# Attention: the denominators' sums of two pairs added up before TensorE reads them

## The diff under test

The sums of two pairs are added up into the even buffer of the first: heads 0 and 1 by GpSimd, heads 2 and 3 by VectorE (`add_two`). `bottoms` then runs once for two pairs, 160 times instead of 320. There are five even buffers instead of three; `att_out` has one buffer instead of two to make room, and the end of a step's work comes one pair later. `packed_weight` and `packed_later` get two buffers. In each slot TensorE takes the score tile ahead of the side tiles, where it was behind them.

```diff
-EVENS, ODDS = 3, 3
+EVENS, ODDS = 5, 3
...
-        if p >= 2:
-            spots[2 * HG + 1].append(use("sum", max(s for s in range(steps) if starts[s] <= p - 2), p - 2))
+        if p >= 4 and p % 2 == 0:
+            spots[2 * HG + 1].append(use("sum", max(s for s in range(steps) if starts[s] <= p - 4), p // 2 - 2))
...
-        att_out = sb("att_out", [P, 2, 2, CH], F32R)
+        att_out = sb("att_out", [P, 2, CH], F32R)
...
         # gpsimd
+            def add_two(p):
+
+                w0 = slot(p, 0)[4]
+                one, other = probs_buffer(p - 1, 0), probs_buffer(p, 0)
+                pool.wait_ge(pair_summed, 2 * p + 1)
+                pool.tensor_tensor(probs[:, one, 0:2, w0:CH], probs[:, one, 0:2, w0:CH], probs[:, other, 0:2, w0:CH],
+                                   ALU.add).then_inc(two_summed[0], 1)
...
                 if p:
                     add_pair(p - 1)
+                if p and p % 2 == 0:
+                    add_two(p - 1)
...
         # vector
+            def add_two(p):
+
+                w0 = slot(p, 0)[4]
+                one, other = probs_buffer(p - 1, 0), probs_buffer(p, 0)
+                dve.wait_ge(pair_summed, 2 * p + 2)
+                nc.vector.tensor_tensor(probs[:, one, 2:4, w0:CH], probs[:, one, 2:4, w0:CH], probs[:, other, 2:4, w0:CH],
+                                        ALU.add).then_inc(two_summed[1], 1)
...
             for p in range(PAIRS):
                 for s in ended(p, 2):
                     read_top(s)
+                if p >= 4 and p % 2 == 0:
+                    add_two(p - 3)
...
         # scalar
                 if h == 0 and half == 0 and p >= EVENS:
-                    act.wait_ge(side_ready, SUMS[p - EVENS].number + 1)
+                    if p % 2:
+                        act.wait_ge(side_ready, SUMS[(p - EVENS) // 2].number + 1)
+                    else:
+                        for part in two_summed:
+                            act.wait_ge(part, (p - EVENS) // 2 + 1)
...
         # tensor
-                p = u.tile
+                p = 2 * u.tile
                 w0 = slot(p, 0)[4]
                 wait_bank(u)
-                pe.wait_ge(pair_summed, 2 * p + 2)
+                for part in two_summed:
+                    pe.wait_ge(part, u.tile + 1)
...
                 for q in range(2 * HG):
+                    take_scores(p, q // HG, q % HG)
                     for u in plan[p][q]:
                         use_side(u)
-                    take_scores(p, q // HG, q % HG)
```

More of the change, by code:

```diff
@@ L419, in side_plan @@
         spots[2 * HG] += [use("spread", s) for s in first] + [use("behind", s) for s in second]
-        if p >= 2:
-            spots[2 * HG + 1].append(use("sum", max(s for s in range(steps) if starts[s] <= p - 2), p - 2))
+        if p >= 4 and p % 2 == 0:
+            spots[2 * HG + 1].append(use("sum", max(s for s in range(steps) if starts[s] <= p - 4), p // 2 - 2))
         plan.append(spots)
-    plan.append([[use("sum", steps - 1, p)] for p in (pairs - 2, pairs - 1)])
+    plan.append([[use("sum", steps - 1, pairs // 2 - n)] for n in (2, 1)])
     assert turned == steps
@@ L489, in attend @@
         packed = sb("packed", [P, CH // DH])
-        packed_weight = sb("packed_weight", [P, CH // DH])
-        packed_later = sb("packed_later", [P, CH // DH])
+        packed_weight = sb("packed_weight", [P, 2, CH // DH])
+        packed_later = sb("packed_later", [P, 2, CH // DH])
         packed_sum = sb("packed_sum", [P, CH // DH])
@@ L518, in attend @@
         scores_ready, probs_ready, probs_selected = sem("scores_ready"), sem("probs_ready"), sem("probs_selected")
-        tops_done, pair_summed = sem("tops_done"), sem("pair_summed")
+        tops_done, pair_summed, two_summed = sem("tops_done"), sem("pair_summed"), [sem(f"two_summed{n}") for n in range(2)]
         side_ready, side_read, weight0_ready = sem("side_ready"), sem("side_read"), sem("weight0_ready")
         neg_max_ready, nm_hi_ready, nm_stored = sem("neg_max_ready"), sem("nm_hi_ready"), sem("nm_stored")
-        weight_packed, packed_later_ready = sem("weight_packed"), sem("packed_later_ready")
+        weight_packed, packed_later_ready = [sem(f"weight_packed{p}") for p in range(2)], sem("packed_later_ready")
         top_read, bottom_read, packed_loaded = sem("top_read"), sem("bottom_read"), sem("packed_loaded")
@@ L526, in attend @@
         att_ready, att_hi_ready, att_lo_ready = sem("att_ready"), sem("att_hi_ready"), sem("att_lo_ready")
-        att_stored = [sem(f"att_stored{p}") for p in range(2)]
+        att_stored = sem("att_stored")
         block = ctx.enter_context(nc.Block())
@@ L570, in pack_weight @@
                 sp.wait_ge(weight0_ready, s + 1)
-                if s:
-                    sp.wait_ge(packed_later_ready, s)
+                if s >= 2:
+                    sp.wait_ge(packed_later_ready, s - 1)
                 for h in range(HG):
-                    sp.dma_start(packed_weight[h * DH:(h + 1) * DH, :], weight0[h * DH:h * DH + 1, s % 2])\
-                        .then_inc(weight_packed, 16)
+                    sp.dma_start(packed_weight[h * DH:(h + 1) * DH, s % 2], weight0[h * DH:h * DH + 1, s % 2])\
+                        .then_inc(weight_packed[s % 2], 16)
             def pack(s):
-                sp.wait_ge(bottom_read, starts[s + 1])
+                sp.wait_ge(bottom_read, starts[s + 1] // 2)
                 if s:
@@ L603, in store @@
                 dst = att_scr[:, gg * P:(gg + 1) * P, b * T + c * CH:b * T + (c + 1) * CH]
-                sp.dma_start(dst.rearrange("w p t -> p w t"), att_out[:, s % 2].bitcast(F32)).then_inc(att_stored[s % 2], 16)
+                sp.dma_start(dst.rearrange("w p t -> p w t"), att_out[:, :, :].bitcast(F32)).then_inc(att_stored, 16)
             for s in range(2):
@@ L631, in _ @@
                     pack_weight(s)
-                for s in ended(p, 8):
+                for s in ended(p, 9):
                     store(s)
+                for s in ended(p, 6):
+                    spread_inverse(s)
                 for s in ended(p, 5):
-                    spread_inverse(s)
+                    store_inverse(s)
                 for s in ended(p, 4):
-                    store_inverse(s)
-                for s in ended(p, 3):
                     pack(s)
             for s in range(STEPS_):
-                if last_pair(s) + 3 >= PAIRS:
+                if last_pair(s) + 4 >= PAIRS:
                     pack(s)
-                if last_pair(s) + 4 >= PAIRS:
+                if last_pair(s) + 5 >= PAIRS:
                     store_inverse(s)
-                if last_pair(s) + 5 >= PAIRS:
+                if last_pair(s) + 6 >= PAIRS:
                     spread_inverse(s)
-                if last_pair(s) + 8 >= PAIRS:
+                if last_pair(s) + 9 >= PAIRS:
                     store(s)
-            for s in att_stored:
-                sp.wait_ge(s, 16 * STEPS_ // 2)
+            sp.wait_ge(att_stored, 16 * STEPS_)
         @block.gpsimd
@@ L715, in add_pair @@
                                        ALU.add).then_inc(pair_summed, 1)
+            def add_two(p):
[4 more added lines that the diff above has]
+                                   ALU.add).then_inc(two_summed[0], 1)
             def count_later(s):
[L719 to L722, removed]
+                pool.wait_ge(weight_packed[s % 2], 16 * HG * (s // 2 + 1))
+                if s >= 2:
+                    pool.wait_ge(packed_sum_ready, s - 1)
+                pool.tensor_tensor(packed_later[:, s % 2], packed_weight[:, s % 2], count[:, s % TC], ALU.mult)\
                     .then_inc(packed_later_ready, 1)
@@ L731, in att_low @@
                 pool.wait_ge(att_hi_ready, s + 1)
-                pool.tensor_tensor(att_out[:, s % 2, 1], quotient[:, :], att_out[:, s % 2, 0].bitcast(F32), ALU.subtract)\
+                pool.tensor_tensor(att_out[:, 1], quotient[:, :], att_out[:, 0].bitcast(F32), ALU.subtract)\
                     .then_inc(att_lo_ready, 1)
             for p in range(PAIRS + 1):
+                for s in ended(p, 8):
+                    att_low(s)
                 for s in ended(p, 7):
-                    att_low(s)
-                for s in ended(p, 6):
                     divide(s)
@@ L750, in _ @@
                     count_later(s)
-                if last_pair(s) + 6 > PAIRS:
+                if last_pair(s) + 7 > PAIRS:
                     divide(s)
-                if last_pair(s) + 7 > PAIRS:
+                if last_pair(s) + 8 > PAIRS:
                     att_low(s)
@@ L799, in add_sums @@
                 dve.wait_ge(side_ready, u.number + 1)
-                if p == starts[s]:
+                if 2 * p == starts[s]:
                     if s >= 2:
@@ L830, in invert @@
                 dve.wait_ge(packed_later_ready, s + 1)
-                nc.vector.tensor_tensor(packed_sum[:, :], packed[:, :], packed_later[:, :], ALU.add).then_inc(packed_sum_ready, 1)
```

(18 more changed lines are left out.)

## What the kernel has to compute

```python
def attn(x, Wq, Wk, Wv, Wo):                      # B=4, T=2048, D=512, 16 heads of 32, f32
    q = (x @ Wq).reshape(B, T, 16, 32)            # k, v alike
    scores = jnp.einsum('bthd,bshd->bhts', q, k) * tril_mask     # masked scores are 0, not -inf
    attn = softmax(scores / T ** 0.5, axis=-1)
    out = jnp.einsum('bhts,bshd->bthd', attn, v).reshape(B, T, 512)
    return out @ Wo

x = x + attn(layernorm(x), ...)
x = x + ffn(layernorm(x), ...)                    # last row only, then a gate on every row
```

## Baseline

| | |
|---|---|
| time, median of 3 (lowest to highest) | 3313.14 us (3312.77 to 3314.31) |
| profiled execution: its own time, span | 3319.45 us, 3317.7 us |
| PE (TensorE) busy | 3147.6 us, 95% |
| DVE (VectorE) busy | 2278.5 us, 69% |
| POOL (GpSimd) busy | 1971.2 us, 59% |
| ACT (ScalarE) busy | 1489.6 us, 45% |

### Its profile

How to read it: one execution, slowest core, us unless ns; L and a number is a source line. 1 busy time by engine, 2 the same in 40 slices (tenths; PEclk the granted TensorE clock), 3 DMA queues, 4 the chain that set the end, 5 groups by cost and what they waited for, 6 DMA issues and landing times. The chain is left out here.

```text
span 3317.7 us, 67360 instructions
## 1 busy us (share of the span) xinstructions
PE 3147.6 (95%) x24876; PEld 2144.0 (65%) x24876; DVE 2278.5 (69%) x5629; ACT 1489.6 (45%) x3153; POOL 1971.2 (59%) x1527
## 2 busy tenths in 40 slices
PE   7999999899999999999999999999999994699997
PEld 6888888556666666666665666666666651188886
DVE  5344342787777787777777777778777741278888
ACT  2222222355555565555565555555555551011111
POOL 0000000567777776777777767776777673079999
PEclk9999999799999999999999999999999997899999
DMA  5455454623333242233332422333314114154542
GB/s 183 173 188 182 174 195 160 134 61 98 83 79 88 59 109 73 70 97 80 82 89 56 111 72 70 99 79 83 87 54 104 40 34 146 65 195 167 186 156 92
DMA packets 254357, 360.99 MB, mean 109 GB/s; under 512 B 54452, under 2 KB 91316, under 8 KB 253544
## 3 DMA queue, kind: packets, MB, share of 16 engines
q1 hardware_dynamic: 254056, 357.00, 36.5%
HBM read 219.00 MB, written 134.75 MB: 107 GB/s over the span
## 5 line engine op out<-in xcount | busy, mean ns | idle before, releaser
L868 ACT ACTIVATE probs<-ps_scores 128x512 f32<-128x512 f32 (+3 forms) x2560 | 1182.4, 543 | 894.6 <-PE ps_scores L921 846.2
L714 POOL TENSOR_TENSOR probs<-probs 128x1024 f32<-128x1024 f32 (+2 forms) x640 | 1231.4, 1945 | 345.6 <-PE ps_top L976 345.6
L940 PE MATMUL ps_side<-k_stack,q_stack 96*128 96x512 f32 (+3 forms) x2560 | 978.3, 396 | 41.4 <-DVE nm_lo L779 15.7
L767 DVE TENSOR_REDUCE maxima<-ps_side 128x1 f32<-128x512 f32 x1536 | 991.6, 683 | 20.7 <-PE ps_side L940 10.1
L921 PE MATMUL ps_scores<-q_stack,k_stack 98*128 98x512 f32 (+3 forms) x2560 | 944.2, 386 | 8.5 <-ACT probs L868 7.2
L940 PEld LDWEIGHTS ps_side<-k_stack,q_stack 96*128 96x128 f32 x2560 | 489.9, 192 | 265.3 <-DVE maxima L767 102.2
L921 PEld LDWEIGHTS ps_scores<-q_stack,k_stack 98*128 98x128 f32 x2560 | 480.4, 189 | 161.5 <-ACT probs L868 71.1
L976 PE MATMUL ps_top<-probs,v_in 128*32 128x512 f32 (+3 forms) x5120 | 538.1, 538 | 0.0
L764 DVE CUSTOM_DVE_ANT_0 ps_side<-ps_side,mask_qk 128x128 f32<-128x128 f32 (+3 forms) x1024 | 496.8, 495 | 24.1 <-PE ps_side L940 15.0
L988 PEld LDWEIGHTS ps_side<-probs,one_of 128*32 128x32 f32 x9216 | 261.7, 111 | 161.9 <-issue 125.2
L988 PE MATMUL ps_side<-probs,one_of 128*32 128x128 f32 x9216 | 314.5, 275 | 8.8 <-POOL probs L714 8.8
(11 more groups left out here) (163 smaller groups left out, 3670.8 us busy)
## 6 DMA issues: line engine op xcount, KB each, us to landing
qk_scr<-qk_out SPq DMA_DIRECT2D x128, 512.0 KB, 2.8
q_stack<-qk_scr SPq DMA_DIRECT2D x192, 256.0 KB, 5.9
k_stack<-qk_scr SPq DMA_DIRECT2D x192, 256.0 KB, 4.6
x_in<-in_L_attn_x SPq DMA_DIRECT2D x32, 1024.0 KB, 10.1
att_scr<-att_out SPq DMA_DIRECT2D x64, 512.0 KB, 3.0
attT<-att_scr SPq DMA_DIRECT2D x32, 1024.0 KB, 8.0
v_scr<-v_out SPq DMA_DIRECT2D x64, 256.0 KB, 2.0
v_in<-v_scr SPq DMA_DIRECT2D x16, 1024.0 KB, 5.7
```

The source lines that it names most:

```text
L714: pool.tensor_tensor(probs[:, one, hs, w0:CH], probs[:, one, hs, w0:CH], probs[:, other, hs, w0:CH], ALU.add).then_inc(pair_summed, 1)
L767: nc.vector.tensor_reduce(to, scores, AX.X, ALU.max).then_inc(side_read, 1)
L868: nc.scalar.activation(probs[:, probs_buffer(p, half), h, w0:CH], ps_scores[:, n % BANKS, w0:CH], ACT.Exp, scale=SCALE).then_inc(probs_rea ...
L940: nc.tensor.matmul(ps_side[:, u.bank, 0:width], q_stack[0:QK_ROWS, c, h, tb * P:(tb + 1) * P], k_stack[0:QK_ROWS, par, h, sc * CH:sc * CH ...
```

## Measured

Slower: a run takes 10.3% more time than it did.

The changed kernel takes 3652.31 us (median of 4 runs, 3649.21 to 3658.62) against 3313.61 us before. The ratio is 1.1025, with a 95% interval of 1.1006 to 1.1044. The profiled execution has a span of 3647.5 us.

The account below looks back on a forecast made before the run. TensorE was taken to bound the attention, busy 294 us of 300. Fewer denominator matmuls save 139 us, some 35 us are given back: 3313 - 105 = 3208 us, range 3168 to 3268.

Parts of the forecast that it names:

- Fewer denominator matmuls bring 139 us: On TensorE in the attention, 5120 of 9216 denominator matmuls are left; 4096 at 34 ns, 139 us, come off.
- GpSimd's 305 us and VectorE's 160 us of extra work fit, and a quarter of the gain, 35 us, is given back.: In the attention, added sums bring GpSimd to 95% and VectorE to 88% of the time left; some 35 us are lost.
- Sums on both engines at once stretch each other: VectorE's sum of two SBUF operands takes 1114 ns in one place, 681 in another; GpSimd's takes 1556.
- the list of added work: In the attention, GpSimd gets 160 sums, about 305 us; VectorE the same sums, 160 us, less 160 denominator readings.
- The strongest way to the other side: GpSimd and VectorE sums slow each other; GpSimd sets 6.9 us a pair, about 3370 us; slower overall had 0.10.
- Score ahead of maximum softens the waits: TensorE's waits for VectorE's maxima before side tiles grow; taking the score tile first softens them; no size given.

## Review

### Why the prediction was wrong

The forecast was 3208 us and the time is 3652 us, slower by 10% where faster was given 0.86.

**The main cause** is that an operation of VectorE with two inputs in SBUF cannot run beside GpSimd's work, and in most of its long executions waited for a whole unbroken run of it. The change gave VectorE 160 such operations (half of each sum of two pairs), and moved 64 tiny ones (`packed_sum`, 128 by 16 elements) to moments when GpSimd is busy. With both turned into reduces of one input and the same length, and nothing else changed, the kernel took 3294.75 us instead of 3652.31. (The reduces leave a part of the denominators out. The one for the pairs also writes 2 elements instead of 1024; the small one writes its 16 as before.) In the changed kernel's trace these 224 operations take 428 us more than they need, single ones up to 17.35 us, and 46 of the 55 that take over 2 us end where GpSimd's run ends or about one undisturbed length later. TensorE, which set the pace before, waited 341 us for VectorE inside the attention, against 24 us before. The Trainium skill ("SBUF — State Buffer", section "Who interferes with whom") says that a VectorE instruction with two SBUF inputs contends with a GpSimd instruction that reads SBUF, and that `tensor_reduce` never contends on this chip. The summary of the same page of the Trainium skill ("Summary: rules for kernel authors") says that of two such instructions the second one to issue fully blocks until the first finishes. The trace agrees on who blocks whom and on the reduce (662 to 1222 ns, never stretched). On how long, only nine of the 55 long executions agree, with a wait for one GpSimd instruction. In the other 46 VectorE waited for the end of the run, for example through seven GpSimd instructions (9.88 us), and the measurement decides.

**What failed step by step.**

- *Fewer denominator matmuls bring 139 us* (4096 at 34 ns). Right in kind, a little large: with no sum of two pairs on either engine the kernel took 3190.86 us, 122 us below the kernel before (125 below its time in the same set of runs). That figure has the new order and the five buffers in it.
- *GpSimd's 305 us and VectorE's 160 us of extra work fit, and a quarter of the gain, 35 us, is given back.* The work was sized well (310 us for GpSimd in the trace), but its price was not. With the two operations of VectorE on one input, GpSimd's half costs 79 us and VectorE's 25, 104 us where 35 were assumed. Each is the difference between two kernels with that half left out. An engine at 89% of the stretch that other engines wait for in lockstep (GpSimd 268 us of 300) already costs most of the gain, and 95% had been read as "fits".
- *Sums on both engines at once stretch each other.* This is the step that failed: its mechanism was named, but its cost was put inside those 35 us. It was read from means in the gate stage (1114 ns for 681) and taken as a slowdown of some tenths of a us. In the gate stage that was so. These are the spread of that line in the kernel before (min/median/max in ns) and one execution with GpSimd's work beside it:

```profile
L1419 DVE TENSOR_TENSOR gated<-gated,x x64: 679/1178/1682, 2929.0 to 3307.4; 128x512 f32<-128x512 f32 x64
```

```profile
3057.89 1.29 POOL L1388 TENSOR_TENSOR gated<-gate,bc_in 128x512 f32<-128x512 f32 x1
3058.14 1.58 DVE L1419 TENSOR_TENSOR gated<-gated,x 128x512 f32<-128x512 f32 x1
3059.14 1.74 POOL L1380 TENSOR_TENSOR x_beta<-x,beta 128x512 f32<-128x512 f32 x1
```

  VectorE waits there for the rest of one GpSimd instruction, 1.0 us at most, and gets in before the next, although that one follows without a gap. In the attention of the changed kernel most executions are also short (medians 1218 and 460 ns), but 46 waited for the end of a run, some for about 16 us, and the gate stage shows nothing of the kind. In all, the stretches add 428 us to VectorE, and curing both took 358 us off the time, where the whole allowance for added work was 35 us. Why VectorE gets in early in one place and not in the other stays open.
- *What the list of added work left out*: `packed_sum`. It took 16 us before, and so was in no sum. Before, GpSimd waited for it: with one buffer, `packed_later` had to wait for `packed_sum`, 177 us in 62 waits over the attention, so that GpSimd mostly stood still while VectorE did its two-input addition. The longest of the 64 additions took 1371 ns. In the trace before, 50 of the 64 had no GpSimd instruction beside them, and the other 14 waited for one that was still running. The second buffer for `packed_later` took GpSimd's wait away (1.8 us are left), and the additions went from 284 to 4197 ns. These two lines are the waits of GpSimd, before and after:

```profile
POOL packed_later L722 <- DVE packed_sum L831: 177.1, 62, 6.7
```

```profile
POOL packed_later L729 <- DVE packed_sum L848: 1.8, 10, 0.2
```

  That the wait was what protected them is read from the two traces and not shown by a run: the change also moved these additions one pair later, and no kernel with the single buffer and the rest of the change was tried.
- *The strongest way to the other side* named the right two engines, but a GpSimd that sets the pace, at 3370 us (its own 6.9 us for each of 320 pairs is 2208 us, 78 more than the attention's 2130, which gives 3391). It was VectorE that stood still, with GpSimd at 229 us of 300, and TensorE behind it for up to 9.45 us at a time.
- *Score ahead of maximum softens the waits.* Borne out: with the order put back in the changed kernel it took 3688.17 us, 36 us more. That TensorE already waited for the maxima was read from its weight loads (82.8 us of idle time); its matmuls waited only 6.0 us for them over the attention.

Part of the loss is TensorE's clock. After the standstill of 9.45 us it was granted 0.50 (1.2 GHz) for the next 4 us, and 0.91 in the mean of a 300 us stretch where it had 1.00. No run takes this part by itself. An estimate is 68 us: TensorE was busy for 3157.9 us, and for 3090.0 us on the same 20780 matmuls in the kernel with both operations on one input, where the granted clock was 0.97 over the span instead of 0.92.

The two sources do not add up. With the sum of two pairs alone made one-input the kernel took 3474.05 us, 178 us less; with `packed_sum` alone made one-input it took 3666.53 us (one execution each), nothing less, because the sums of two pairs then took 490 us instead of 333. Only both together give 358 us.

### What to carry to other kernels

Before moving work onto VectorE beside a busy GpSimd, list every VectorE operation with two inputs in SBUF, also the tiny ones, and ask what keeps GpSimd still at that moment; a wait that seems idle may be what keeps the two apart. As a worst case, price such an operation by GpSimd's longest run without a gap, and look at the minimum, median and maximum of a line instead of its mean. Where one of a set of such operations is cured, the next one may take over its waits, as it did here in one of two cases.

### What the runs showed of the hardware

- A VectorE `tensor_tensor` with both inputs in SBUF, started 0.11 us after a GpSimd instruction, ended 1.07 us after the end of seven gapless GpSimd instructions, that one included: 9.88 us for a sum of 1.2. A 128 by 16 addition took up to 16.5 us in the same way. So the wait can last to the next gap in GpSimd's run: it did in 46 of 55 executions over 2 us. In the other nine (3.4 to 3.5 us) it was for one instruction, and GpSimd's next one waited in turn. What decides is not shown.
- GpSimd waits in turn where VectorE was first: 3.16 us for a sum of 2.38. GpSimd was busy 2324.1 us in the changed kernel and 2268.7 us, with the same 1687 instructions, where both VectorE operations had one input.
- A `tensor_reduce` of the same 1024 elements from SBUF took 1208 ns in the median and 1222 at most beside the same GpSimd work.
